# A new order of every engine's steps and another access pattern of the gate's product, in a kernel of a Mamba layer, quantised FFNs and a long convolution on eight cores

## The chip, the cores and the metric

One Trainium2 chip, one program on 8 cores. Each core computes a quarter of one of the two sequences. The metric is the device time in microseconds of the slowest core. The cores exchange nothing while they run.

## The reference

The input is x of shape (2, 2048, 128). Four layers follow, each `x = x + layer(layernorm(x))`, all in float32:

```
attn_a(u):  z, xBC, dt = split(u @ W_in);  xBC = silu(causal_conv4(xBC) + b)
            h_t = exp(dt A) h_(t-1) + dt x_t B_t;   y = h_t C_t + D x      (4 heads, 64 x 64 state)
            y = rmsnorm(y * silu(z)) @ W_out;   h = u + y
            return h + silu(rmsnorm(h) @ w1 + b1) @ w2 + b2
ffn(u):     6-bit values in blocks of 32, for u and the weight;  q(u) @ q(w).T + bias
attn_b(u):  irfft(rfft(u, 2L) * rfft(filter, 2L));   filter = gelu(pos @ W1 + b1) @ W2 + b2
ffn(u):     as above
```

## The kernel before

A core holds the whole sequence up to what it needs: 2048 tokens are 4 blocks of 512 (`NBK`), each block 4 chunks of 128 tokens (16 chunks, `C`), two chunks are a pair (8 pairs). A block's 512 tokens lie on 128 partitions by 4 rows a partition (`S` = 4): token 4p + s is row s of partition p. In the stage of attn_a the tokens lie along the free dimension in their order.

Work per pair: `project`, `project_bc` and `project_z` on TensorE, `raw` and the silus on ScalarE, `conv` on VectorE, `x_turn`, then `inputs` on GpSimd. Work per chunk: `decays` (a scan on VectorE), `decayed_c`, `products` on TensorE, `weigh` on VectorE, `state` and `scan` on TensorE, then `carry` and `collect` on VectorE; state(c) waits for carry and collect of chunk c - 1. `gate` multiplies YT (the scan's output) with ZT (silu of z) into GB.

GB is laid out as (partition, m, s, q): the remainder s of the token by 4 has 128 columns of its own, so that `rows_ss` and `rows_out` take the 128 tokens of one s as a contiguous stationary operand. So the gate turns the tokens' order (q s) into (s q).

Work per block, behind its four gates: `square` on ScalarE, `rows_ss` and `rows_out` on TensorE, `gate_norm` (VectorE), `gate_root` (GpSimd), `h_rows` (VectorE), `mean_squares` (ScalarE), `h_norm`, `h_root` (GpSimd), `make_hn` (ScalarE), `hn_turn`, `up` with `mlp_silu`, `down`, `mlp_out` (VectorE), `xhat`, fourteen `quant_step`s in two parts (slots DVE_QA and DVE_QB) and `quantised` (one half on GpSimd, one on VectorE), `q_turn`, `ffn`, `ffn_out`, `ffn_mean`, `variance3`, `ffn_root` (GpSimd), `norm3`, `block_dft`, `block_even`, `convolve` (two halves on VectorE). Each core also computes the filter's spectrum (`filter_first`, `filter_gelu`, `filter_second`, `filter_bias`, `filter_dft`, `filter_even`, `filter_spectrum`, `filter_quad`) in the gaps. At the end stand the inverse transform and the last ffn, outside the table.

Group 0 (chunks 0 to 3) and group 1 (the rest) have their decays made apart: `step_sums`, `step_sizes`, `decay_sums`, `group_decays`, `decay_turn`, `take_rows`; then SyncE stores the rows to memory and reads them back spread over the partitions (`read_rows`, four chunks ahead); behind group 0's first four reads it issues the late loads of weights (`late_loads`), which `weights` and `add_bias` wait for.

What sets the order: each engine runs one loop over slots t from -64 to 231 and issues, at each slot, the steps that the table of constants puts there (lines 269 to 357). A chunk's step with constant k is issued at slot k + 8c, a pair's at k + 16j, a block's at the slot in its tuple. Within a slot the order is that of the loop's lines. Each engine executes in that order, and semaphores make it wait for what it needs. So a slot is no time; only the order on an engine matters. TensorE also has `keep_warm` products ahead of the last spectra.

Of the kernel before, what the change touches and what calls it, by code (L numbers as in the profile page):

```python
# [63 lines left out]
def build(nc, x, w_in, conv_w, conv_b, dt_bias, a_log, d_param, norm_w, w_out, rms_w, mlp_w1, mlp_b1,  # L64
          mlp_w2, mlp_b2, f_w1, f_b1, f_w2, f_b2, q_w, q_b, masks, dft, idft, pos, pick, out):
    ctx = ExitStack()
    with ctx:
# [229 lines left out]
        ACT_BN = -8
        ACT_SQ = 18
        ACT_SX = -22
        ACT_RAW = -37  # L300
        ACT_SZ = -10
        ACT_SBC = -17
        ACT_UT = (-56, -6, -6, -6)
        ACT_ALOG = -40
        ACT_GROUP0 = (-46, -33, -25)
        ACT_GROUP = (-2, 14, 21)
        ACT_GELU = (-25, 0, 1, 2)
        ACT_WEIGHT = 31
        ACT_TURN = (53, 91, 125, 162)
        ACT_N3 = (112, 138, 197, 224)  # L310
        ACT_HAT = (70, 111, 138, 196)
        ACT_VAR2 = (70, 112, 154, 204)
        ACT_VAR3 = (102, 133, 190, 216)
        ACT_NORM = (48, 85, 122, 155)
        ACT_UP0 = (53, 92, 125, 189)
        ACT_UP1 = (54, 101, 127, 189)
        ACT_MS = (43, 78, 117, 145)
# [7 lines left out]
        DVE_CONVX = -24
        DVE_STATS = -17
        DVE_ROWS = -12
        DVE_GROUP0 = (-55, -29, -7)
# [11 lines left out]
        DVE_CONV0 = (131, 169, 211, 213)  # L340
        DVE_CONV1 = (134, 182, 212, 221)
        DVE_MLP = (66, 108, 135, 184)
        POOL_STATS = (-64, -18)
        POOL_WBC = -50
# [5 lines left out]
        POOL_MLP = (65, 95, 143, 176)  # L350
        POOL_LN3 = (108, 146, 187, 219)
        POOL_FFN = (67, 123, 154, 194)
        POOL_ROOT2 = (88, 142, 169, 198)
# [507 lines left out]

# [1052 lines left out]
```

## Time and profile before

| | us |
|---|---|
| median of 3 runs | 243.48 (243.3 to 245.88) |
| the profiled execution | 241.64 |
| its slowest core's span (core 2) | 239.7 |
| spans of the 8 cores | 234.6 to 239.7 |
| busy: TensorE / VectorE / ScalarE / GpSimd | 200.8 / 188.2 / 131.8 / 100.9 |

The profile is of one execution and shows the slowest core. A busy share is an average over stages that wait for different things, so the stages are read one by one. The span runs from the first to the last instruction of a core; the profiled execution's own time is 1.9 us longer.

### The profile page before, as it was taken

How to read it: one execution, taken by the hardware profiler on the slowest of the kernel's cores; microseconds unless marked ns; L12 is line 12 of the kernel's file. 1: busy time of each engine (PE TensorE's matmuls, PEld its weight loads, DVE VectorE, ACT ScalarE, POOL GpSimd, SP SyncE). 2: the span in 40 equal slices, each digit the busy share in tenths (PEclk: the TensorE clock that was granted, in tenths of full speed). 3: DMA queues.
4: the chain of work that ended last, by engine and by line, in shares of the span. 5: the costliest groups of instructions: out<-in, count | busy, mean ns of one | idle time of the engine just before them, and what ended most of it. 6: DMA issues, size and time to landing. Idle time of an engine off the chain costs nothing.

```text
span 239.7 us, 4285 instructions; the slowest of 8 cores (234.6 to 239.7 us)
## 1 busy us (share of the span) xinstructions
PE 200.8 (84%) x1335; PEld 162.9 (68%) x1335; DVE 188.2 (78%) x525; ACT 131.8 (55%) x385; POOL 100.9 (42%) x122
## 2 busy tenths in 40 slices
PE   0547879989898998699979999969987959978983
PEld 0424558568875785587856769848975859877883
DVE  2229562999899999637799998996884988799992
ACT  2025768798518562595649658656785637230031
POOL 6020330270497459692342974076247044200051
PEclk9999998899999999799979999985995886888887
DMA  4790496000059823112005400200000000000001
GB/s 129 188 220 12 122 144 144 0 0 3 8 167 124 108 55 80 32 35 52 16 1 84 51 0 4 87 1 0 3 1 0 3 1 0 0 3 0 0 1 44
DMA packets 13462, 11.53 MB, mean 48 GB/s; under 512 B 3712, under 2 KB 10048, under 8 KB 13376
## 3 DMA queue, kind: packets, MB, share of 16 engines
q1 hardware_dynamic: 12256, 11.19, 22.8%
q10 hardware_dynamic: 1184, 0.08, 0.4%
q8 instruction: 10, 0.16, 0.3%
q14 instruction: 12, 0.10, 0.1%
HBM read 10.93 MB, written 0.33 MB: 47 GB/s over the span
## 4 chain that ended last, share of the span: by engine, by line
PE 29%; DVE 26%; issue 16%; POOL 12%; ACT 8%; DMA 6%; SPq 1%; DVEq 0%; POOLq 0%; ACTq 0%
DMA FW<-in_L_attn_b_W_dram 6%; PE bank L1757 4%; DVE XC L743 3%; PE bank L1569 3%; PE bank L1717 3%; PE bank L1704 3%; PE bank L1740 3%; POOL WX L498 2%; PE bank L1502 2%; DVE ES L807 2%; DVE FILT L1001 1%; PE bank L1727 1%; DVE YT L844 1%; PE bank L1558 1%; DVE GB L857 1%
## 5 line engine op out<-in xcount | busy, mean ns | idle before, releaser
L1757 PE MATMUL bank<-MK 128*128 128x128 f32 x162 | 24.4, 320 | 5.0 <-DVE reg L895 2.7
L1757 PEld LDWEIGHTS bank<-MK 128*128 128x128 f32 x162 | 23.0, 230 | 6.3 <-DVE reg L895 2.9
L743 DVE SCALAR_TENSOR_TENSOR XC<-XR,CW,XC 128x256 f32<-128x256 f32 x48 | 23.0, 544 | 4.4 <-ACT XC L1166 4.4
L498 POOL TENSOR_TENSOR WX<-XN,DWT 128x512 f32<-128x512 f32 x8 | 12.6, 1581 | 31.4 <-ACT XN L1202 23.9
L807 DVE TENSOR_TENSOR_SCAN ES<-rows,MK 128x512 f32<-128x512 f32 x16 | 22.0, 1377 | 0.1
L1248 ACT ACTIVATE reg<-bank,B 128x256 f32<-128x256 f32 x32 | 14.2, 474 | 11.2 <-PE bank L1704 11.0
L1569 PE MATMUL bank<-UT,WBC 128*128 128x256 f32 x64 | 18.2, 435 | 0.0
L1704 PE MATMUL bank<-reg,W 128*128 128x256 f32 x64 | 18.1, 439 | 0.2
L1704 PEld LDWEIGHTS bank<-reg,W 128*128 128x128 f32 x64 | 13.7, 228 | 4.0 <-ACT reg L1248 0.5
L1569 PEld LDWEIGHTS bank<-UT,WBC 128*128 128x128 f32 x64 | 13.7, 221 | 3.1 <-issue 1.0
L1717 PEld LDWEIGHTS bank<-W,reg 128*128 128x128 f32 x128 | 15.3, 196 | 0.2
L1717 PE MATMUL bank<-W,reg 128*128 128x128 f32 x128 | 15.3, 279 | 0.0
L1133 ACT ACT_TABLE_LOAD x10 | 12.8, 1283 | 4.2 <-POOL ROWS L483 4.1
L1656 PE MATMUL bank<-CTE,HS 64*64 64x128 f32 x128 | 14.2, 299 | 0.0
L1653 PE MATMUL bank<-MT,XDT 128*64 128x128 f32 x128 | 13.7, 292 | 0.3
L953 DVE SCALAR_TENSOR_TENSOR X<-bank,rs,reg 128x128 f32<-128x128 f32 x20 | 5.9, 346 | 9.6 <-PE bank L1740 9.5
L826 DVE TENSOR_TENSOR MT<-ES,bank 128x512 f32<-128x512 f32 x16 | 10.9, 679 | 2.5 <-ACT BN L1209 2.5
L1558 PE MATMUL bank<-UT,WI 128*128 128x256 f32 x32 | 12.3, 523 | 0.6 <-ACT XN L1202 0.6
L857 DVE TENSOR_TENSOR GB<-YT,ZT 128x256 f32<-128x256 f32 x16 | 12.4, 776 | 0.0
L521 POOL TENSOR_TENSOR rgate<-gvar,NEGH 128x4 f32<-128x4 f32 x4 | 4.4, 1093 | 16.1 <-DVE gvar L865 16.1
L1502 PE MATMUL bank<-reg,FW 128*128 128x512 f32 x8 | 6.2, 866 | 5.3 <-DMA FW<-in_L_attn_b_W_dram 3.2
L1512 PE MATMUL bank<-MK,UN 128*128 128x128 f32 x16 | 2.9, 313 | 9.0 <-DVE UN L702 8.1
(199 smaller groups left out, 544.2 us busy)
## 6 DMA issues: line engine op xcount, KB each, us to landing
rows<-decay_rows SPq DMA_DIRECT2D x16, 256.0 KB, 5.2
rows<-decay_rows SPq DMA_DIRECT2D x32, 64.0 KB, 5.0
X<-in_tokens_dram SPq DMA_DIRECT2D x4, 256.0 KB, 7.3
reg<-in_pos_dram SPq DMA_DIRECT2D x1, 512.0 KB, 12.0
G<-in_dft_dram SPq DMA_DIRECT2D x1, 512.0 KB, 9.0
W<-in_L_attn_a_mlp_w_dram SPq DMA_DIRECT2D x2, 256.0 KB, 6.2
rows<-in_idft_dram SPq DMA_DIRECT2D x1, 512.0 KB, 3.6
WI<-in_L_attn_a_W_in_dram SPq DMA_DIRECT2D x1, 322.0 KB, 4.8
```

Of the source, the lines that this page charges most:

```text
L498: pool.tensor_tensor(flat(WX[:, u]), flat(XN[:, u]), wide(DWT, j), ALU.mult).then_inc(wx_ready, 1)
L743: ins = dve.scalar_tensor_tensor(out=dst, in0=XR[:, u, m, k:k + PT], scalar=CW[:, m, k:k + 1], in1=dst, op0=ALU.mult, op1=ALU.add)
L807: dve.tensor_tensor_scan(ES[:, :, :].rearrange("p h t -> p (h t)"), DAR[:, c % 4, :], IDENT4, 0.0, ALU.mult, ALU.add).then_inc(es_ready, 1)
L857: dve.tensor_tensor(GB[:, i % 2, :, :, k * P // S:(k + 1) * P // S], by_class(YT[:, c % 2]), by_class(ZT[:, c // 2 % 4, :, c % 2 * P:(c % ...
L1248: act.activation(H1T[:, u, f], UP_B[(FM * u + f) % 3], ACT.Silu, bias=B1[:, f:f + 1]).then_inc(h1_ready, 1)
L1558: mm = pe.matmul(X_B[:, m * PT:(m + 1) * PT], WI[:, DIN + m * P:DIN + (m + 1) * P], UT[:, cols], start=True, stop=True)
L1569: mm = pe.matmul(BC_B, WBC[:, k, :], UT[:, j * PT + k:(j + 1) * PT + k], start=(k == 0), stop=(k == TAPS - 1))
L1653: pe.matmul(y_of(hh), XDT[:, j % 2, e, hh, :], MT[:, c % 3, hh, :], start=True, stop=False)
L1656: mm = pe.matmul(y_of(hh), HS[n, c % 2, hh // 2], CTE[n, c % 2, hh // 2], start=False, stop=True)
L1704: pe.matmul(UP_B[k % 3], W1[:, f * P:(f + 1) * P], HNT[:, u], start=True, stop=True).then_inc(up_psum, 1)
L1717: mm = pe.matmul(OUT_B[:, s * D:(s + 1) * D], H1T[:, u, f, o:o + P], W2[:, f, :], start=(f == 0), stop=(f == FM - 1))
L1757: pe.matmul(bank[7][:, 0:P], IDENT, IDENT, start=True, stop=True)
```

## The change

Two things. First, 79 of the table's 88 constants get other values, so that steps of every engine are issued in another order. No step is added or removed: TensorE has 151, ScalarE 144, VectorE 166 and GpSimd 47 in the table, as before. SyncE's order is the same.

Second, the gate's product names its three operands in another order. Before, it walks (m, s, q): both inputs at a step of 4 elements, the output contiguous. After, it walks (m, q, s): both inputs contiguous, the output in runs of four elements 128 elements apart.

```
@@ the table, cut to the constants that the prediction speaks of
...
-        PE_SUMS0 = (-62, -36, -33)
-        PE_F1 = (-38, -6, 3, -23)
+        PE_SUMS0 = (-45, -24, -21)
+        PE_F1 = (-22, -8, -6, -17)
-        PE_X = -40
+        PE_X = -39
-        PE_SUMS = (-4, 12, 16)
+        PE_SUMS = (-4, 1, 9)
...
-        PE_FFN = (85, 121, 166, 208)
-        PE_DFT0 = (117, 143, 192, 214)
-        PE_DFT1 = (117, 150, 193, 227)
-        PE_SS = (45, 70, 111, 138)
-        PE_TURN = (55, 89, 126, 154)
-        PE_QUANT = (83, 120, 162, 197)
-        PE_ROWS = (45, 69, 110, 138)
+        PE_FFN = (91, 133, 160, 201)
+        PE_DFT0 = (115, 148, 189, 210)
+        PE_DFT1 = (122, 152, 208, 227)
+        PE_SS = (39, 69, 110, 147)
+        PE_TURN = (55, 88, 135, 159)
+        PE_QUANT = (84, 122, 159, 197)
+        PE_ROWS = (37, 70, 115, 147)
...
-        DVE_CTE = -7
-        DVE_GATED = 8
+        DVE_CTE = -10
+        DVE_GATED = 6
-        DVE_GROUP = (-7, -6, 19)
-        DVE_WEIGHTS = (19, 17)
-        DVE_FFN = (101, 130, 156, 199)
-        DVE_SELECT = (106, 146, 184, 216)
-        DVE_GATE = (43, 71, 114, 136)
-        DVE_HROWS = (47, 75, 116, 139)
-        DVE_QB = (70, 113, 150, 195)
-        DVE_NORM = (52, 81, 121, 148)
+        DVE_GROUP = (-4, -1, 15)
+        DVE_WEIGHTS = (0, 14)
+        DVE_FFN = (99, 121, 166, 198)
+        DVE_SELECT = (105, 126, 178, 225)
+        DVE_GATE = (42, 74, 114, 142)
+        DVE_HROWS = (44, 77, 115, 145)
+        DVE_QB = (71, 113, 162, 194)
+        DVE_NORM = (48, 81, 118, 164)
...
-        POOL_GATE = (43, 73, 122, 159)
-        POOL_NORM = (52, 87, 141, 159)
-        POOL_QUANT = (81, 125, 165, 197)
+        POOL_GATE = (37, 75, 117, 149)
+        POOL_NORM = (53, 84, 129, 158)
+        POOL_QUANT = (75, 126, 159, 194)
-        DVE_VF = (23, 23, 45, 53)
+        DVE_VF = (18, 21, 36, 53)
...
@@ gate(c)
-                by_class = lambda rows: rows.rearrange("p m (q s) -> p m s q", s=S)
-                dve.tensor_tensor(GB[:, i % 2, :, :, k * P // S:(k + 1) * P // S], by_class(YT[:, c % 2]),
-                                  by_class(ZT[:, c // 2 % 4, :, c % 2 * P:(c % 2 + 1) * P]), ALU.mult).then_inc(gate_ready, 1)
+                in_order = lambda rows: rows.rearrange("p m (q s) -> p m q s", s=S)
+                dve.tensor_tensor(GB[:, i % 2, :, :, k * P // S:(k + 1) * P // S].rearrange("p m s q -> p m q s"),
+                                  in_order(YT[:, c % 2]), in_order(ZT[:, c // 2 % 4, :, c % 2 * P:(c % 2 + 1) * P]), ALU.mult)\
+                    .then_inc(gate_ready, 1)
```

## Rows read from the trace of the kernel before

**Rows 1.** Cores: span and mean granted TensorE clock.
```profile
core 0: 234.6 us, clock 0.942
...
core 2: 239.7 us, clock 0.907
```

**Rows 2.** Core 2: length, PE, PEld, DVE, ACT, POOL busy, clock, DMA share, GB/s.
```profile
45.00:95.00 50.00, 46.72 (x371) 36.71 (x371) 48.61 (x97) 30.95 (x77) 28.72 (x36) 1.00 0.35 63
95.00:120.00 25.00, 22.19 (x150) 17.96 (x150) 15.99 (x47) 15.94 (x48) 13.85 (x18) 0.92 0.15 37
120.00:160.00 40.00, 37.09 (x285) 28.43 (x283) 38.82 (x100) 26.64 (x93) 20.54 (x19) 0.97 0.18 34
160.00:182.00 22.00, 18.52 (x115) 16.40 (x116) 18.07 (x64) 16.07 (x58) 11.85 (x15) 0.81 0.00 1
182.00:240.00 58.00, 47.50 (x296) 43.11 (x295) 45.34 (x145) 19.24 (x66) 14.60 (x19) 0.77 0.02 5
```

**Rows 3.** Two tiles' VectorE products: ns min/median/max, first and last start.
```profile
L857 DVE TENSOR_TENSOR GB<-YT,ZT x16: 599/623/1616, 46.5 to 161.5; 128x256 f32<-128x256 f32 x16
L816 DVE TENSOR_TENSOR CTE<-rows,CT x16: 388/396/1434, 33.4 to 152.1; 128x256 f32<-128x256 f32 x16
```

**Rows 4.** TensorE's instructions in time, the head: start us, length us, idle before.
```profile
16.93 2.08 PE L1502 MATMUL bank<-reg,FW 128*128 128x512 f32 x2 [3.24 <-DMA FW<-in_L_attn_b_W_dram]
...
21.07 1.92 PE L1558 MATMUL bank<-UT,WI 128*128 128x256 f32 x4
...
42.51 0.70 PE L1639 MATMUL bank<-WX,BN 128*64 128x128 f32 x4
```

**Rows 5.** ScalarE's instructions in time, the head.
```profile
17.24 1.01 ACT L1166 ACTIVATE XC<-bank,CB,CW 128x256 f32<-128x256 f32 x2
...
21.32 0.37 ACT L1347 ACTIVATE ROWS<-bank 16x255 f32<-16x255 f32 x1 [0.69 <-PE bank L1548]
```

**Rows 6.** GpSimd's instructions in time, the whole span.
```profile
42.18 1.27 POOL L587 TENSOR_TENSOR X<-X,B 128x512 f32<-128x512 f32 x1 [6.08 <-DMA QB<-in_L_ffn_bias_dram]
...
87.64 1.41 POOL L383 TENSOR_TENSOR VF<-AB 128x256 f32<-128x256 f32 x2 [0.17 <-DVE AB L781]
...
94.97 1.24 POOL L521 TENSOR_TENSOR rrms<-gvar,NEGH 128x4 f32<-128x4 f32 x1
...
156.90 1.01 POOL L521 TENSOR_TENSOR rgate<-gvar,NEGH 128x4 f32<-128x4 f32 x1 [7.25 <-DVE gvar L865]
```

**Rows 7.** VectorE's instructions in time, 44 to 64 us.
```profile
45.09 0.29 DVE L834 TENSOR_TENSOR HS<-HD_,bank 128x128 f32<-128x128 f32 x1 [0.25 <-issue]
...
45.30 0.60 DVE L844 SCALAR_TENSOR_TENSOR YT<-XC,DPC,bank 128x128 f32<-128x128 f32 x2
...
61.61 0.48 DVE L787 TENSOR_SCALAR WO<-WO,NW 128x128 f32<-128x128 f32 x2
...
62.01 0.48 DVE L788 TENSOR_SCALAR W<-W,RW 128x512 f32<-128x512 f32 x1
```

**Rows 8.** TensorE's instructions in time, 90 to 182 us.
```profile
96.99 1.02 PE L1690 MATMUL bank<-MK,reg 128*128 128x128 f32 x4 [2.14 <-ACT reg L1231]
...
160.84 1.11 PE L1727 MATMUL bank<-MK,XQ 128*128 128x128 f32 x4 [1.05 <-POOL XQ L580]
...
181.17 1.27 PE L1690 MATMUL bank<-MK,reg 128*128 128x128 f32 x4 [2.55 <-ACT reg L1231]
```

**Rows 9.** VectorE's instructions in time, 160 to 183 us.
```profile
164.11 0.35 DVE L953 SCALAR_TENSOR_TENSOR X<-bank,rs,reg 128x128 f32<-128x128 f32 x1 [1.95 <-PE bank L1740]
...
173.30 0.29 DVE L895 SCALAR_TENSOR_TENSOR reg<-bank,reg 128x128 f32<-128x128 f32 x1 [0.90 <-PE bank L1717]
...
178.27 0.74 DVE L1030 SCALAR_TENSOR_TENSOR XSEL<-X,PICK,XSEL 128x512 f32<-128x512 f32 x1
...
178.93 0.16 DVE L886 TENSOR_SCALAR gvar<-MS 128x4 f32<-128x4 f32 x1
...
181.48 0.72 DVE L926 TENSOR_TENSOR XQ<-QV,qs 128x256 f32<-128x256 f32 x1
```

More of the change, by code:

```diff
@@ L272, in build @@
         PE_BC = -18
-        PE_XTURN = -16
+        PE_XTURN = -15
         PE_G = -9
-        PE_Z = -11
-        PE_X = -40
-        PE_SUMS = (-4, 12, 16)
-        PE_UN = (-63, -15, -10, -8)
-        PE_SUMS0 = (-62, -36, -33)
-        PE_F1 = (-38, -6, 3, -23)
-        PE_F2 = (7, 10, 10, 17)
-        PE_FILTER = (14, 18, 19, 20, 29, 30, 33, 49)
-        PE_FFN = (85, 121, 166, 208)
-        PE_DOWN1 = (61, 110, 136, 182)
-        PE_DFT0 = (117, 143, 192, 214)
-        PE_DFT1 = (117, 150, 193, 227)
@@ L287, in build @@
-        PE_SS = (45, 70, 111, 138)
-        PE_TURN = (55, 89, 126, 154)
-        PE_QUANT = (83, 120, 162, 197)
-        PE_UP0 = (57, 94, 127, 171)
-        PE_UP1 = (59, 106, 131, 179)
-        PE_DOWN0 = (59, 108, 135, 179)
-        PE_ROWS = (45, 69, 110, 138)
-        PE_WEIGHT = 26
-        ACT_XN = -12
-        ACT_HD = -2
[L297 to L317, printed above, removed]
@@ L318, in build @@
-        ACT_QUANT = (83, 121, 171, 215)
+        PE_Z = -13
+        PE_X = -39
+        PE_SUMS = (-4, 1, 9)
+        PE_UN = (-61, -10, -10, -7)
+        PE_SUMS0 = (-45, -24, -21)
+        PE_F1 = (-22, -8, -6, -17)
+        PE_F2 = (5, 7, 13, 18)
+        PE_FILTER = (13, 19, 20, 22, 25, 26, 26, 47)
+        PE_FFN = (91, 133, 160, 201)
+        PE_DOWN1 = (62, 110, 146, 185)
+        PE_DFT0 = (115, 148, 189, 210)
+        PE_DFT1 = (122, 152, 208, 227)
+        PE_SS = (39, 69, 110, 147)
@@ new lines, in build @@
+        PE_TURN = (55, 88, 135, 159)
+        PE_QUANT = (84, 122, 159, 197)
+        PE_UP0 = (58, 92, 137, 167)
+        PE_UP1 = (58, 106, 140, 172)
+        PE_DOWN0 = (58, 108, 145, 184)
+        PE_ROWS = (37, 70, 115, 147)
+        PE_WEIGHT = 35
+        ACT_XN = -14
+        ACT_HD = -2
+        ACT_BN = -9
+        ACT_SQ = 15
+        ACT_SX = -18
+        ACT_RAW = -39
+        ACT_SZ = -13
+        ACT_SBC = -18
+        ACT_UT = (-58, -17, -17, -10)
+        ACT_ALOG = -48
+        ACT_GROUP0 = (-40, -25, -22)
@@ L319, in build @@
+        ACT_GROUP = (-2, 3, 9)
+        ACT_GELU = (-21, -4, 0, 0)
+        ACT_WEIGHT = 37
+        ACT_TURN = (51, 86, 124, 175)
+        ACT_N3 = (112, 141, 198, 227)
+        ACT_HAT = (66, 109, 139, 196)
+        ACT_VAR2 = (69, 117, 152, 196)
+        ACT_VAR3 = (106, 126, 193, 222)
+        ACT_NORM = (47, 81, 123, 174)
+        ACT_UP0 = (51, 92, 124, 190)
+        ACT_UP1 = (51, 100, 124, 192)
+        ACT_MS = (46, 78, 116, 141)
+        ACT_QUANT = (81, 119, 184, 208)
         DVE_CARRY = 3
@@ L320, in build @@
         DVE_COLLECT = 3
-        DVE_DECAYS = -7
-        DVE_CTE = -7
-        DVE_GATED = 8
+        DVE_DECAYS = -8
+        DVE_CTE = -10
+        DVE_GATED = 6
         DVE_WEIGH = -5
[L325 to L328, printed above, removed]
-        DVE_GROUP = (-7, -6, 19)
-        DVE_FB = (10, 12, 15, 23)
-        DVE_WEIGHTS = (19, 17)
-        DVE_FFN = (101, 130, 156, 199)
-        DVE_LN3 = (103, 134, 171, 207)
-        DVE_SELECT = (106, 146, 184, 216)
@@ L335, in build @@
-        DVE_GATE = (43, 71, 114, 136)
-        DVE_HROWS = (47, 75, 116, 139)
-        DVE_QA = (67, 113, 138, 185)
-        DVE_QB = (70, 113, 150, 195)
-        DVE_NORM = (52, 81, 121, 148)
[L340 to L344, printed above, removed]
-        POOL_IN = -8
-        POOL_BIAS = (3, 17, 105, 144)
-        POOL_VF = (33, 37, 48, 66)
-        POOL_GATE = (43, 73, 122, 159)
@@ L349, in build @@
-        POOL_NORM = (52, 87, 141, 159)
[L350 to L353, printed above, removed]
-        POOL_QUANT = (81, 125, 165, 197)
-        DVE_VF = (23, 23, 45, 53)
-        ACT_FEVEN = (20, 22, 36, 39)
-        ACT_EVEN = (119, 149, 214, 228)
+        DVE_CONVX = -25
+        DVE_STATS = -19
+        DVE_ROWS = -16
+        DVE_GROUP0 = (-40, -32, -16)
+        DVE_GROUP = (-4, -1, 15)
@@ new lines, in build @@
+        DVE_FB = (8, 10, 11, 16)
+        DVE_WEIGHTS = (0, 14)
+        DVE_FFN = (99, 121, 166, 198)
+        DVE_LN3 = (102, 128, 179, 204)
+        DVE_SELECT = (105, 126, 178, 225)
+        DVE_GATE = (42, 74, 114, 142)
+        DVE_HROWS = (44, 77, 115, 145)
+        DVE_QA = (69, 112, 145, 190)
+        DVE_QB = (71, 113, 162, 194)
+        DVE_NORM = (48, 81, 118, 164)
+        DVE_CONV0 = (124, 175, 209, 222)
+        DVE_CONV1 = (129, 180, 216, 226)
+        DVE_MLP = (65, 111, 131, 182)
@@ new lines, in build @@
+        POOL_STATS = (-63, -28)
+        POOL_WBC = -31
+        POOL_IN = -8
+        POOL_BIAS = (-1, 24, 106, 122)
+        POOL_VF = (27, 28, 45, 70)
+        POOL_GATE = (37, 75, 117, 149)
+        POOL_NORM = (53, 84, 129, 158)
+        POOL_MLP = (68, 88, 141, 163)
+        POOL_LN3 = (106, 143, 187, 201)
+        POOL_FFN = (79, 130, 147, 188)
+        POOL_ROOT2 = (102, 129, 182, 200)
+        POOL_QUANT = (75, 126, 159, 194)
+        DVE_VF = (18, 21, 36, 53)
+        ACT_FEVEN = (9, 20, 28, 31)
@@ L359, in chunk @@
+        ACT_EVEN = (113, 150, 202, 230)
         def chunk(t, first, c0):
```

## The prediction

> **What bounds the kernel now.** I read the cores first [rows 1]. The time is the slowest core's. Core 2 has a span of 239.7 us in an execution of 241.64 us, 1.9 us lie around the span. Core 0 does the same work in 234.6 us, at a mean granted clock of 0.942 against 0.907.
>
> Next the stretches of core 2 [rows 2]. From 45 to 95 us VectorE is busy 48.61 of 50 us and TensorE 46.72 of 50; from 120 to 160 us 38.82 and 37.09 of 40. These are the two stretches of the scan over chunks. VectorE has nearly no slack there, TensorE little. From 95 to 120 us VectorE falls to 15.99 of 25, since TensorE does the first block's MLP. From 160 us on no engine is full: what counts is the chain from one block's product to the next step, through ScalarE, GpSimd and VectorE. So a microsecond off VectorE is worth most of itself in the two scan stretches and little elsewhere, and after 160 us the order of short steps decides.
>
> The change has two parts that I cost apart: the gate's access pattern, and the new slots. I listed each engine's steps by slot for both tables and compared the neighbours. Most neighbours stay; only a swap that puts a step behind another engine's answer, or frees it from one, is worth a term.
>
> **Part 1, the gate's product.** Now both operands are read at a step of 4 elements (16 bytes) and written contiguously; after it both are read contiguously and the output is written at a step of 128 elements (512 bytes) inside runs of 4. Sixteen products of 256 elements have a median of 0.623 us. The nearest contiguous product of the same size, the one that makes CTE, has 0.396 [rows 3]. The difference, 0.227 us, is what strided operands cost. No row shows VectorE writing at such a step. Bounds: free writes give 0.396 us, a gain of 0.227 each; a write that costs as much as both strided reads gives 0.623, no gain; twice that would be a loss of 0.227 each. I take the free end, since one strided stream is left of two and the write lets the next element go on, but with a clear chance for the middle. Thirteen of the sixteen gates lie in the two dense stretches: 13 x 0.227 = 2.95 us; TensorE is 93% busy there too, so I count 0.7 of it: **-2.1 us**, between +2.1 and -2.95.
>
> The trace shows a price of 0.227 us on strided reads [rows 3]. The Trainium skill (Advanced Engine Details and Errata, SBUF Cachelines) says that SBUF has 16-byte lines, that two hits on a line are needed to hide its latency, and that another line at each access costs time. Its wording is "accesses", not reads. By that rule the new writes, each 512 bytes from the last, pay too and the gate stays near 0.62 us. That is the first rival below.
>
> **Part 2a, the head.** Three moves on TensorE: decay_sums(0) goes ahead of filter_first(0), project(1) goes ahead of it as well, and project_bc(0) goes ahead of filter_first(3). Before, the decay sums stood behind filter_first(0), which waited 3.24 us for a load [rows 4]. Now they are done early, but decay_turn(0) stands behind project(1) and filter_first(0): ScalarE's raw(0) ends at 18.25 us [rows 5], plus 1.92 us for project(1) and 2.08 for filter_first(0) [rows 4], plus some 0.6 for the turn, gives 22.85 against 21.32 for the start of the row copy [rows 5]. So the rows leave for memory 1.5 us later, and all of SyncE's later loads with them, since they are queued behind. The last of these released GpSimd at 42.18 [rows 6], now at about 43.7. That matters because weights() moves on VectorE from slot 19 to ahead of carry(0): it now waits for that load. Its three scalings take 0.48 + 0.48 us with their overlap some 0.9 [rows 7], which puts carry(0) at about 44.5, against 45.09 before [rows 7]. TensorE is there in time: its first state product was at 42.51 [rows 4], its queue has one filter product more ahead of it (1 us) and waits less. Gain at carry(0) 0.6 us; and the 0.9 us of weights() no longer lie in the dense stretch. weigh(0) and decays(1) also run while VectorE would wait. Sum **-1.5 us**, between 0 and -2.5.
>
> **2b, block 0's norm.** Before, TensorE waited 2.14 us at 96.99 for the normed rows [rows 8], whose root stood on GpSimd behind filter_quad(2) until 94.97 [rows 6]. Now filter_spectrum(2) and h_norm(0) come earlier on VectorE, but GpSimd does gate_root(0) ahead of inputs(3), so both wait for the sums of squares, and quad(2) follows: root 1.0, inputs 2.1 (two products of some 1.04), quad 7.3 [rows 6]. That puts h_root(0) 10.4 us behind the sums; TensorE has 10.7 us of work in between instead of about 10. The hole shrinks by some **0.8 us**, bounds 0 and -2.7. Had inputs(3) missed its product there would be a new wait, but it has 3 us and needs 2.
>
> **2c, the end of the scan.** Before, gate_root(2) stood on GpSimd ahead of quantised(1) and waited till 156.90 for the sums of block 2 [rows 6], since TensorE made these after the last chunk's products. So the quantised rows came at 160.8, and TensorE waited 1.05 us at 160.84 [rows 8]. Now rows_ss(2) precedes state(14), the root is early, and block_dft's second half fills TensorE behind scan(15). I take the 1.05 us and a part of the smaller waits: **-1.2 us**, bounds 0 and -2.
>
> **2d, ffn_out(1) ahead of carry(15).** VectorE was idle 1.95 us ahead of ffn_out(1) at 164.11 [rows 9] and had done carry, collect and gate of chunk 15 before it. Now these three (0.29, 0.60 and 0.62 us [rows 3, 7]) follow, as does select(1), 0.74 us [rows 9]: together 2.2 us of work behind ffn_out(1) and ahead of mlp_out(2), which waited 0.90 us for TensorE at 173.30 [rows 9]. With the overlap of pipelined starts 1.75 - 0.90: **+0.85 us**, bounds 0 and +1.3.
>
> **2e, h_norm(3) behind the rest of quantised(2).** Before, h_norm(3) ran at 178.93, straight behind h_rows(3) and select(1), and the last six quantising steps after it, to 182.20 [rows 9]. Even so TensorE waited 2.55 us for hn_turn(3) at 181.17 [rows 8]. Now the steps come first. They took 3.1 us beside GpSimd and I count 2.6 without it; select(1) is gone from there, 0.66 us. h_norm(3) moves by +2.0 us. Behind it are queued h_root(3), then GpSimd's half of quantised(2), ScalarE's hn(3), and on TensorE hn_turn(3), q_turn(2), ffn(2) and all of block 3's MLP. The covering work is none: TensorE already waits there. **+2.0 us**, bounds +1 and +2.6.
>
> The queues: ScalarE's table loads stay ten in both orders, since each visit to another table has the same neighbours in number. SyncE reads the decay rows four chunks ahead behind decays(c) and decayed_c(c); decayed_c comes up to three slots earlier, decays one, so nothing there comes later but the 1.5 us of 2a, which decays(0) does not feel: VectorE reaches it later than the rows land.
>
> The other moves (later-half steps that keep their neighbours, block_dft(2)'s second half behind ffn(3), variance2(3) ahead of norm3(2)) I cost at nothing: VectorE is still busy with block 2's spectrum when their answers come. If that cover is gone they cost up to 1 us.
>
> **Sum.** -2.1 - 1.5 - 0.8 - 1.2 + 0.85 + 2.0 = -2.75 us. The profiled execution would take 241.64 - 2.75 = 238.9 us. The median of the runs shown is 243.48, so I forecast 243.48 - 2.75 = **240.7 us**. The bounds of the unknown terms span -9 to +6 if all fell together, -6 to +1 if they are mixed. About 1% (2.4 us) is what a measurement of this kernel can tell from no change.
>
> **Rivals.** *The gate is no cheaper.* Strided writes take the strided reads' price. For it: the 0.227 us [rows 3]; against it: one stream instead of two. The other terms stay: -0.65, **242.8 us**.
>
> *The slow clock goes too.* Core 2 lies 5.1 us behind core 0 [rows 1], and mean clock from 160 to 182 us is 0.81, where core 2 had waited for GpSimd just before. If 2b and 2c close those waits, TensorE keeps its 2.4 GHz through the MLPs and some 4 of the 5.1 us come on top: **236.7 us**. Against it: from 182 us on the clock is 0.77 as well, at a place that stays.
>
> *The tail is paid and the scan gains nothing* (slower). Place: TensorE's wait for hn_turn(3). All that VectorE saves before 160 us ends in waits for TensorE, which has 93% of both dense stretches to itself, and 2d and 2e bring +2.85 at their full price. It decides as soon as scan(15) ends less than 0.5 us earlier than before. 243.48 + 2.85 = **246.3 us**.
>
> **How the numbers follow.** Forecast 0.38, gate no cheaper 0.22, clock too 0.20, tail alone 0.20. Faster by over 1% (below 241.05) is the clock case, two thirds of the forecast and a little of the gate case: 0.48. Within 1%: the rest of the forecast and most of the gate case, 0.30. Slower: nearly all of the last, a little of the second: 0.22. The range holds the forecast, the gate case and most of both outer ones: 235.5 to 246.8.
>
> **What would show it.** The gate's median at 0.40 or at 0.62 us. carry(0) near 44.5 us, behind weights(). h_root(0) behind quad(2) with a TensorE hole of 1 to 2 us. The root of block 2's gate before the quantised rows of block 1. VectorE's carry(15) after ffn_out(1). A wait of hn_turn(3) above 4 us. It would be wrong if the scan stretches wait somewhere that I have not seen, as each of some 500 steps has a new neighbour or time, or if the clock falls elsewhere.

## The result and the profile after

The change makes the kernel slower. After it the median of 5 runs is 254.35 us (249.71 to 254.74), beside it the kernel before has 243.94 us. The ratio is 1.030, 95% interval 1.020 to 1.039. In some executions the cores of one die run at a lower granted clock and take longer; the ratio leaves these out, so it is below that of the two medians, and of run e5 below, whose profile is such an execution, die 0 alone (cores 0 to 3) is read. I had forecast 240.7 us, range 235.5 to 246.8: wrong side, outside the range. The profiled execution took 249.71 us, 8.1 more than that of the kernel before.

The cores of the kernel after [rows 1]:

```profile
core 2: 247.6 us, clock 0.922
...
core 6: 242.0 us, clock 0.914
core 7: 247.7 us, clock 0.915
```

The mean clock of the eight cores is 0.923, before it was 0.930. Where it fell is said below. The stretches of core 7 [rows 2]:

```profile
45.00:95.00 50.00, 43.82 (x327) 34.60 (x327) 44.47 (x88) 27.34 (x74) 23.86 (x30) 0.93 0.25 57
95.00:120.00 25.00, 22.44 (x146) 18.14 (x145) 14.92 (x39) 14.81 (x44) 15.98 (x22) 0.86 0.18 49
120.00:160.00 40.00, 35.81 (x270) 27.51 (x269) 39.59 (x101) 25.00 (x79) 15.73 (x16) 0.93 0.11 34
160.00:182.00 22.00, 19.44 (x135) 16.91 (x134) 14.66 (x54) 12.71 (x48) 11.31 (x13) 0.89 0.00 1
182.00:248.00 66.00, 47.88 (x325) 42.81 (x324) 50.22 (x165) 25.40 (x92) 18.33 (x24) 0.89 0.02 5
```

From 45 to 95 us VectorE is now idle for 5.5 us and TensorE for 6.2, against 1.4 and 3.3 on core 2 before. The gate [rows 3]:

```profile
L857 DVE TENSOR_TENSOR GB<-YT,ZT x16: 597/612/1675, 45.4 to 175.7; 128x256 f32<-128x256 f32 x16
```

0.612 us against 0.623, where the contiguous product that makes CTE has a median of 0.420 on this core: the strided write costs what the two strided reads did. That agrees with the rule of the Trainium skill (Advanced Engine Details and Errata, SBUF Cachelines) that another line at each access costs time.

**Where the time went.** One core's trace mixes the change with each core's own scatter, so I took milestones on all eight cores and averaged them: the first product of state(0), (4), (8), (15), the sums of block 3 (rows_ss(3)), hn_turn(3), and the end. The first column is the time of state(0), the last the span, the others are the lengths between (0-4 is from state(0) to state(4)), us:

```
kernel                     state(0)  0-4   4-8   8-15  15-ss3 ss3-hn hn-end  span
before                       41.3   32.0  35.1  48.7   13.5    8.5   58.1   237.2
after                        39.1   34.1  37.6  50.2   15.3   11.2   57.6   245.1
e1 gate only                 41.7   32.0  34.6  50.2   12.7    8.4   57.7   237.3
e2 order only                40.1   34.9  37.6  48.4   15.4   12.5   57.2   246.1
e3 block steps old           40.4   34.6  34.9  56.5   13.1    8.2   57.7   245.4
e4 block 0 old               39.3   36.4  34.7  52.0   13.3   12.5   58.2   246.4
e5 conv(2) late (cores 0-3)  40.8   32.9  37.5  50.0   15.3   11.3   57.4   245.2
e6 norm(0) behind            39.9   36.4  35.2  49.7   15.3   11.9   57.6   246.0
e7 h_norm(3) first           40.4   35.2  36.3  50.0   15.3    9.9   57.7   244.8
e8 scan end                  40.4   35.7  36.9  48.2   15.4   11.5   57.8   245.9
e9 four repairs              39.7   33.0  35.3  48.4   15.4    9.2   57.2   238.2
e10 five repairs             40.0   33.0  35.5  48.4   14.6    8.0   57.4   236.9
e11 before, conv(2) beside   41.9   33.6  35.4  49.2   13.4    8.4   57.8   239.7
e12 before, new head         43.3   32.7  34.6  48.9   13.1    8.4   57.8   238.8
e13 e10, old gate            41.0   32.8  36.1  47.6   14.8    8.1   57.4   237.8
e14 e10 again                39.8   32.8  35.5  48.3   14.6    8.1   57.3   236.4
e15 e10, weights() back      41.0   34.9  35.2  48.6   14.6    8.0   57.2   239.5
```

After minus before: -2.2 at state(0), then +2.1, +2.5, +1.5, +1.8, +2.7, -0.5: +7.9 us. Only the head and, by half a microsecond, the tail gain.

Each line is one execution, so it matters how well a stretch repeats. e14 is e10 once more, and every stretch is within 0.2 us. e1 has the order of before: its stretches agree within 0.8 us, but for 8-15, which is 1.5 longer. So the +1.5 of 8-15 is not clear by itself. The steps from state(13) to state(15) are steadier: 16.6 to 16.9 us in the four kernels with the old scan (before, e1, e11, e12), 18.0 after. State(0) comes at 39.1 to 41.0 us in the thirteen profiles with the new head and at 41.3 to 41.9 in three with the old one (before, e1, e11), so the head's gain is nearer 1.5 us than 2.2.

**The clock.** The mean granted clock of the cores fell from 0.94 to 0.85 in chunks 4 to 8 and from 0.98 to 0.75 between rows_ss(3) and hn_turn(3), and rose from 0.86 to 0.92 behind that. At the lower of the two levels the same product takes longer: rows_out(2) has 1.95 us on every core before and 3.62 on five cores after, on core 7 behind a wait of 1.30 us (shown below). So part of the loss comes through the clock, behind the new waits; no run tells how much. It isn't the whole: e10 below has 0.85 in chunks 4 to 8 as well, and takes 35.5 us there.

**Chunks 0 to 4.** VectorE of core 7, then its GpSimd, then TensorE:

```profile
41.81 1.60 DVE L787 TENSOR_SCALAR WO<-WO,NW 128x128 f32<-128x128 f32 x2 [1.03 <-DMA QB<-in_L_ffn_bias_dram]
43.33 0.48 DVE L788 TENSOR_SCALAR W<-W,RW 128x512 f32<-128x512 f32 x1
43.72 0.28 DVE L834 TENSOR_TENSOR HS<-HD_,bank 128x128 f32<-128x128 f32 x1
...
45.81 5.03 DVE L743 SCALAR_TENSOR_TENSOR XC<-XR,CW,XC 128x256 f32<-128x256 f32 x6
```

```profile
46.22 1.35 POOL L498 TENSOR_TENSOR WX<-XN,DWT 128x512 f32<-128x512 f32 x1 [3.09 <-ACT XN L1203]
47.53 1.22 POOL L499 TENSOR_TENSOR XDT<-XN,DT 128x512 f32<-128x512 f32 x1
48.71 1.45 POOL L587 TENSOR_TENSOR X<-X,B 128x512 f32<-128x512 f32 x1
```

```profile
53.40 1.16 PE L1602 MATMUL bank<-FW,reg 128*128 128x128 f32 x8 [3.31 <-DVE FILT L771]
```

The head came out nearly as forecast: carry(0) at 43.72 us behind weights(). But conv(2) takes 5.03 us, where it had 2.46 on core 2 before, since GpSimd's inputs(1) and bias(0) now start inside it. TensorE waits 3.31 us for the filter's product queued behind it on VectorE. In the kernel before, on core 2, GpSimd came as conv(2) ended:

```profile
46.99 2.46 DVE L743 SCALAR_TENSOR_TENSOR XC<-XR,CW,XC 128x256 f32<-128x256 f32 x6
49.44 1.98 POOL L498 TENSOR_TENSOR WX<-XN,DWT 128x512 f32<-128x512 f32 x1 [6.00 <-ACT XN L1202]
```

After, conv(2) kept 2.44 us on cores 3 to 6, and there chunks 0 to 4 take 32.8 us in the mean; on the other four it has 3.2 to 5.0 us, and they take 35.5. Work of VectorE beside GpSimd is nothing new: the eight convs of a core sum to 23.2 us before and 23.7 after (mean of the cores). Before, conv(4) and conv(6) had some 3.3 us each; now they have 2.4, and conv(2) has the contention, with TensorE waiting behind it. A further 1.2 us lies between state(2) and state(4), 17.6 us on every core after and 16.4 on every core before. Its cause stays open.

**Chunk 5.** TensorE and VectorE of core 7:

```profile
81.01 2.78 PE L1681 MATMUL bank<-WO,GB 128*128 128x128 f32 x16
...
83.71 0.44 PE L1640 MATMUL bank<-WX,BN 128*64 128x128 f32 x4
```

```profile
87.86 0.16 DVE L866 TENSOR_SCALAR gvar<-bank 128x4 f32<-128x4 f32 x1 [2.98 <-PE bank L1669]
87.96 0.29 DVE L834 TENSOR_TENSOR HS<-HD_,bank 128x128 f32<-128x128 f32 x1
```

rows_out(0) stands ahead of state(5), and gate_norm(0) waits 2.98 us for the sums (L1669), with carry(5) behind it. State(5) starts 8.2 us after state(4) in the mean of the cores, 5.0 before.

**The end.** TensorE [rows 8], VectorE [rows 9] and GpSimd [rows 6] of core 7:

```profile
153.36 1.84 PE L1669 MATMUL bank<-ONES,SQ 128*128 128x1 f32 x16
...
158.67 2.04 PE L1750 MATMUL bank<-reg,G 128*128 128x128 f32 x8 [1.30 <-ACT reg L1293]
160.50 3.62 PE L1681 MATMUL bank<-WO,GB 128*128 128x128 f32 x16
164.05 0.70 PE L1640 MATMUL bank<-WX,BN 128*64 128x128 f32 x4
...
179.31 1.92 PE L1669 MATMUL bank<-ONES,SQ 128*128 128x1 f32 x16 [2.12 <-ACT SQ L1217]
...
190.00 1.28 PE L1691 MATMUL bank<-MK,reg 128*128 128x128 f32 x4 [3.46 <-ACT reg L1232]
```

```profile
159.58 0.42 DVE L927 TENSOR_TENSOR XQ<-QV,qs 128x256 f32<-128x256 f32 x1
160.02 0.16 DVE L866 TENSOR_SCALAR gvar<-bank 128x4 f32<-128x4 f32 x1
...
164.36 1.13 DVE L879 SCALAR_TENSOR_TENSOR reg<-bank,rgate,UN 128x128 f32<-128x128 f32 x4 [2.81 <-PE bank L1681]
...
169.92 0.35 DVE L954 SCALAR_TENSOR_TENSOR X<-bank,rs,reg 128x128 f32<-128x128 f32 x1 [3.70 <-POOL reg L571]
...
175.72 0.61 DVE L857 TENSOR_TENSOR GB<-YT,ZT 128x256 f32<-128x256 f32 x1
...
187.63 0.42 DVE L927 TENSOR_TENSOR XQ<-QV,qs 128x256 f32<-128x256 f32 x1
187.97 0.16 DVE L887 TENSOR_SCALAR gvar<-MS 128x4 f32<-128x4 f32 x1
```

```profile
160.26 1.01 POOL L521 TENSOR_TENSOR rgate<-gvar,NEGH 128x4 f32<-128x4 f32 x1 [5.90 <-DVE gvar L866]
...
166.30 1.02 POOL L521 TENSOR_TENSOR rrms<-gvar,NEGH 128x4 f32<-128x4 f32 x1 [2.43 <-DVE gvar L887]
...
168.55 1.27 POOL L571 TENSOR_TENSOR reg<-reg,QB 128x512 f32<-128x512 f32 x1
```

State(15) stands behind 1.30 us of waiting and 3.62 of row products. VectorE's h_rows(2) (L879) waits 2.81 us for the same products, with h_norm(2) behind it. So GpSimd's h_root(2) at 166.30 waits too, and ffn_residual(1) (L571) is queued behind h_root(2). ffn_out(1) on VectorE idles 3.70 us for it, and carry(15) and gate(15) come after. So the sums of block 3 wait 2.12 us for ScalarE's square of that gate. hn_turn(3) waits 3.46 us, h_norm(3) being behind the quantising steps.

### The profile page after: what moved, and what is told of

Its sections match the earlier page's. It is cut to its first block, busy times and chain, and to the rows that moved or that the text cites. A ratio compares the mean times of both kernels' runs of the same rounds, so it can differ in the third digit from the quotient of the medians.

```text
span 247.7 us, 4287 instructions; the slowest of 8 cores (242.0 to 247.7 us)
## 1 busy us (share of the span) xinstructions
PE 199.5 (81%) x1335; PEld 161.4 (65%) x1335; DVE 189.8 (77%) x525; ACT 132.2 (53%) x385; POOL 97.1 (39%) x122
## 4 chain that ended last, share of the span: by engine, by line
issue 26%; POOL 21%; DVE 19%; PE 16%; ACT 9%; DMA 5%; ACTq 1%; POOLq 0%; DVEq 0%
DMA CBC<-in_L_attn_a_conv_b_dram 5%; ACT L1134 3%; DVE XC L743 2%; PE bank L1705 2%; POOL VF L383 2%; PE bank L1741 2%; POOL rrms L521 2%; PE bank L1559 2%; POOL VF L385 2%; POOL rs L521 2%; DVE FILT L1002 1%; PE bank L1718 1%; POOL VF L514 1%; PE bank L1570 1%; POOL XDT L499 1%
## 5 line engine op out<-in xcount | busy, mean ns | idle before, releaser
L743 DVE SCALAR_TENSOR_TENSOR XC<-XR,CW,XC 128x256 f32<-128x256 f32 x48 | 26.2, 614 | 2.2 <-ACT XC L1167 2.2
L1758 PE MATMUL bank<-MK 128*128 128x128 f32 x162 | 21.7, 294 | 7.1 <-DVE reg L896 3.4
L1758 PEld LDWEIGHTS bank<-MK 128*128 128x128 f32 x162 | 20.4, 206 | 8.4 <-DVE reg L896 3.6
L498 POOL TENSOR_TENSOR WX<-XN,DWT 128x512 f32<-128x512 f32 x8 | 9.6, 1197 | 34.4 <-ACT XN L1203 34.4
L1705 PE MATMUL bank<-reg,W 128*128 128x256 f32 x64 | 17.1, 425 | 0.0
L1570 PE MATMUL bank<-UT,WBC 128*128 128x256 f32 x64 | 15.8, 390 | 0.0
L1570 PEld LDWEIGHTS bank<-UT,WBC 128*128 128x128 f32 x64 | 12.0, 194 | 1.5
L1340 ACT ACTIVATE HD_<-HS,ETOT 128x64 f32<-128x64 f32 x32 | 9.3, 342 | 6.8 <-DVE HS L834 6.7
L1750 PE MATMUL bank<-reg,G 128*128 128x128 f32 x64 | 9.8, 309 | 2.9 <-ACT reg L1293 2.9
L1681 PE MATMUL bank<-WO,GB 128*128 128x128 f32 x64 | 11.6, 358 | 0.0
## 6 DMA issues: line engine op xcount, KB each, us to landing
reg<-in_pos_dram SPq DMA_DIRECT2D x1, 512.0 KB, 11.2
```

Of the source, the lines that this page charges most:

```text
L743: ins = dve.scalar_tensor_tensor(out=dst, in0=XR[:, u, m, k:k + PT], scalar=CW[:, m, k:k + 1], in1=dst, op0=ALU.mult, op1=ALU.add)
L1570: mm = pe.matmul(BC_B, WBC[:, k, :], UT[:, j * PT + k:(j + 1) * PT + k], start=(k == 0), stop=(k == TAPS - 1))
L1705: pe.matmul(UP_B[k % 3], W1[:, f * P:(f + 1) * P], HNT[:, u], start=True, stop=True).then_inc(up_psum, 1)
L1758: pe.matmul(bank[7][:, 0:P], IDENT, IDENT, start=True, stop=True)
```

## The experiments

Ratios are to the kernel before, run beside it on the same chip, 95% interval in brackets.

**e1 and e2: one part each.** e1 is the kernel before with the new gate; e2 the kernel after with the old one:

```diff
-in_order = lambda rows: rows.rearrange("p m (q s) -> p m q s", s=S)
+by_class = lambda rows: rows.rearrange("p m (q s) -> p m s q", s=S)
```

> The kernel before with only the gate's new access pattern, every slot old. Theory A (the order costs the time, the gate's form nothing): the gate keeps 0.60 to 0.63 us, the time is that of before within 0.5 us (0.998 to 1.002). Theory B (the strided write loads the memory beside it, so that the convolution's steps, 0.614 against 0.544 us, and GpSimd's become longer): +3 to +7 us with the old order too.

> The kernel after with only the gate's old access pattern, every slot new. Theory A: as after, about +7 us over before (1.025 to 1.035). Theory B: the order alone gives at most +3 us, or the gain of 0.65 us that the prediction's other terms add up to.

e1: 0.9973 [0.9929, 1.0017]. e2: 1.0428 [1.0384, 1.0472]. The order costs the time. Theory B is out: the new pattern alone costs nothing in the whole (the 1.5 us more in 8-15 lie in the one step from state(10) to state(11), 8.3 against 6.7 us). In e2 the loss is in the same stretches as in after, but for 8-15.

**e3 and e4: half the order back.** e3 has the old values in all 40 tables of the blocks' steps (the diff shows one), e4 in the first entry of each alone, which is block 0's (here 45).

```diff
-PE_ROWS = (37, 70, 115, 147)
+PE_ROWS = (45, 69, 110, 138)
...
```

> The kernel after, with the slots of all steps of the four blocks (norms, MLPs, spectra, quantising, on every engine) put back; the head, the loads, the filter products, the scan's own steps and the gate stay new. Theory A1 (the head gains 2 to 3 us, the blocks' steps lose 10): about -2.5 us against before, 241.5 (0.985 to 0.995). Theory A2 (the new periodic slots of the scan lose it, chunk 4 to 5 for instance, where a step of 6 to 9 us stands against 4.8 to 6.4): as after, +5 to +8 us.

> The kernel after, with the slots of block 0's steps alone put back (gate_norm(0) behind weigh(6), rows_out(0) behind state(5), gate_root(0) behind inputs(3), ScalarE's silu around hd(7), and so on). Theory A1: the step of +4 us at chunk 5 goes, 250.3 (about 4 us below after, 1.010 to 1.017 of before); the +2 at the last chunk and the +2.5 to hn_turn(3) stay. Rival (time saved in block 0 runs into waits for other things later on, since block 0 has slack up to 120 us): as after, within 1 us.

e3: 1.0358 [1.0306, 1.0410]; e4: 1.0365 [1.0325, 1.0405]. Both gains failed to come, and the table shows why the halves mislead. Stretch 4-8 and the end are healed in e3 (34.9, 13.1, 8.2), yet 8-15 takes 56.5 us. A mix of two orders has queues of its own: in e3's core 2 ScalarE's square stood ahead of x_hat and waited for TensorE's sums, and VectorE and then TensorE waited for ScalarE. ScalarE, VectorE and TensorE:

```profile
163.10 0.63 ACT L1217 ACTIVATE SQ<-GB 128x512 f32<-128x512 f32 x1 [1.97 <-PE bank L1669]
```

```profile
164.34 0.42 DVE L666 TENSOR_REDUCE qs<-XH 128x8 f32<-128x256 f32 x1 [3.68 <-ACT XH L1258]
```

```profile
166.73 3.76 PE L1750 MATMUL bank<-reg,G 128*128 128x128 f32 x16 [3.73 <-ACT reg L1293]
```

e4 heals 4-8 with block 0's steps alone (34.7 us). But its 8-15 grows to 52.0, and its 15-ss3 is 13.3 although ffn_out(1) still stands ahead of carry(15): what a place costs depends on what came before it. So A1 was neither shown nor refuted by the totals; from here on I moved single steps and read the stretch.

**e5 to e8: one place each, in the kernel after.**

e5:

```diff
-for j in pair(t, DVE_CONVX, 0):
+for j in [j for j in range(PAIRS) if t == DVE_CONVX + 2 * STEP * j + 5 * (j == 2)]:
```

> The kernel after, with conv(2) alone five slots later on VectorE, behind weigh(2), when GpSimd is through inputs(1) and bias(0). Theory C (two engines beside each other: conv(2) takes 2.4 to 5.0 us and decays(2) 1.2 to 2.3, by core, as GpSimd's three products start some 0.5 to 1.6 us into it, TensorE then waits 3.3 us for the filter and runs on at the slow clock): all cores show conv(2) at about 2.45 us, chunks 0 to 2 last 14 to 15 us everywhere instead of 13.5 to 19, and the slowest core gains 2 to 3 us (0.988 to 0.992 of after). Rival (VectorE is late at chunk 4 anyway, by the filter work put ahead of carry(2)): no gain beyond 0.5 us, chunk 4 starts where it did.

e6:

```diff
-PE_ROWS = (37, 70, 115, 147)
+PE_ROWS = (39, 70, 115, 147)
...
-DVE_GATE = (42, 74, 114, 142)
+DVE_GATE = (43, 74, 114, 142)
```

> The kernel after, with gate_norm(0) one slot later on VectorE (behind carry(5) and weigh(6) instead of ahead of them) and rows_out(0) two slots later on TensorE (behind state(5) and scan(5), not ahead). Theory D (carry(5) stands 3 us behind a wait for sums that TensorE makes after scan(5), and state(5) behind 2.8 us of row products at the slow clock): the step from chunk 4 to 5 falls from 8.2 (mean of the cores) to about 6, 5 to 6 gains a little, chunk 8 starts 2 to 3 us earlier, total -2 us. Rival (block 0's norm comes as much later as the scan earlier, TensorE waits for it at the end of chunk 7): chunk 8 starts where it did and the total is the same.

e7:

```diff
-DVE_NORM = (48, 81, 118, 164)
+DVE_NORM = (48, 81, 118, 161)
```

> The kernel after, with h_norm(3) ahead of the last steps of quantised(2) on VectorE, as it was before. The prediction's term 2e is +2.0 us: hn_turn(3) should come 2 to 2.7 us earlier after rows_ss(3) (8.5 to 9.2 us, mean of the cores, against 11.2) and the whole 2 us less. Rival (h_norm(3) waits for something else, square(7) or GpSimd's root): under 0.7 us.

e8:

```diff
-PE_ROWS = (37, 70, 115, 147)
+PE_ROWS = (37, 70, 110, 147)
...
-POOL_FFN = (79, 130, 147, 188)
+POOL_FFN = (79, 124, 147, 188)
```

> The kernel after, with two steps of the end of the scan back at their old neighbours: rows_out(2) ahead of state(14) on TensorE, ffn_residual(1) ahead of quantised(1) and h_root(2) on GpSimd. Theory E (rows_out(2) stands behind the second half's spectrum product, and VectorE's ffn_out(1) waits 3.7 us for GpSimd): chunk 15 starts 1 to 2 us earlier, ffn_out(1) waits less than 1 us, total -2 to -3 us. Rival (it only moves the 1.95 us wait that stood there before): -0.5 to 0 us.

Ratios: e5 1.0236 [1.0149, 1.0323], e6 1.0360 [1.0297, 1.0423], e7 1.0362 [1.0297, 1.0427], e8 1.0418 [1.0352, 1.0484]. By these alone no repair is told from the kernel after. The stretches tell more. The comparison is with the kernels that lack the same repair:
- e5, 0-4: 32.9 us against 34.1 to 36.4 (mean 35.5 of after, e2, e4, e6, e7, e8), -2.6. conv(2) has 2.46 us on every core. Theory C holds. That it is the contention and not conv(2)'s place shows in the six kernels without the repair: on the 10 of their 48 cores where conv(2) kept 2.44 to 2.46 us, chunks 0 to 4 take 32.9 us in the mean, on the others 36.2.
- e6, 4-8: 35.2 against 36.3 to 37.6 (mean 37.2 of after, e2, e5, e7, e8), -2.0. The step to chunk 5 falls from 8.2 to 6.2 us, but the next one grows from 7.4 to 10.4: the sum is what counts. Theory D, for its two steps together; neither was moved alone.
- e7, ss3-hn: 9.9 against 11.2 to 12.5 (mean 11.8 of after, e2, e4, e5, e6, e8), -1.9. The prediction's +2.0, with its place.
- e8, 8-15: 48.2 against 48.4 to 50.2 (mean 49.7 of after, e2, e5, e6, e7), -1.5, but e2 has 48.4 without the repair. The steps from state(13) to state(15) settle more: 15.9 to 16.1 us in the six kernels with the repair (e8, e9, e10, e13, e14, e15), 17.2 to 18.0 in five without it (after, e2, e5, e6, e7), though e4 has 16.3. ffn_out(1) still waits for GpSimd (3.0 to 3.2 us on all cores of e9), so only half of theory E holds.

**e9 and e10: together.** e9 is e5 to e8 in one kernel; e10 adds:

```diff
-DVE_FFN = (99, 121, 166, 198)
+DVE_FFN = (99, 127, 166, 198)
...
-DVE_SELECT = (105, 126, 178, 225)
+DVE_SELECT = (105, 127, 178, 225)
```

> The kernel after with the edits of the four runs before together: conv(2) behind weigh(2), gate_norm(0) and rows_out(0) behind carry(5) and scan(5), h_norm(3) ahead of the rest of quantised(2), rows_out(2) ahead of state(14) and ffn_residual(1) ahead of quantised(1). Theory F (the loss is the sum of four places that don't touch each other): by the mean over the cores -2.6 us in chunks 0 to 4, -1.9 in 4 to 8, -2.0 in 8 to 15, -1.7 from rows_ss(3) to hn_turn(3), -8 in all: mean span 238 instead of 246, ratio to before 0.998 to 1.010. Rival (what is saved at one place is lost at the next, since the four steps each ran into other waits): more than half of it comes back, ratio 1.02 or more.

> As the four repairs, and ffn_out(1) and select(1) behind carry(15), collect(15) and gate(15) on VectorE. The prediction's term 2d is +0.85 us; by theory F, in which square(7) and the sums of block 3 wait for gate(15), the stretch from state(15) to rows_ss(3) falls from 15.3 us (mean of the cores) to 13.5 and the whole by 1.8 us more: mean span 236, ratio 0.990 to 1.002. Rival (mlp_out(2) needs the place and waits): 0 to +1 us.

e9: 1.0043 [1.0013, 1.0072]; e10: 0.9920 [0.9880, 0.9959], 241.23 us median of 12. The four take 6.9 of the 7.9 us off the mean span, the fifth 1.3 more, and 3.0 of the slowest core's time (0.0123 of 242.8). **e10 is faster than both kernels**, than the one before by 0.8%, and e14 repeats it. Its core 0 near the end, TensorE:

```profile
164.35 0.66 PE L1728 MATMUL bank<-MK,XQ 128*128 128x128 f32 x4 [1.09 <-POOL XQ L580]
...
183.11 1.02 PE L1691 MATMUL bank<-MK,reg 128*128 128x128 f32 x4 [2.55 <-ACT reg L1232]
```

The waits of 1.09 and 2.55 us are those of before [rows 8], 1.05 and 2.55: the end is nearly the old one again (22.6 us from state(15) to hn_turn(3), 22.0 before).

**e11: the contention made, in the kernel before.** conv(2) one slot later:

```diff
-for j in pair(t, DVE_CONVX, 0):
+for j in [j for j in range(PAIRS) if t == DVE_CONVX + 2 * STEP * j + (j == 2)]:
```

> The kernel before, with conv(2) alone one slot later on VectorE, behind decays(2) and CTE(2), so that it lies beside GpSimd's inputs(1) and bias(0); nothing else changed. Theory C: conv(2) takes 4 to 5 us instead of 2.46 on most cores, TensorE waits 2.5 us longer for the filter, chunks 0 to 4 last 2 to 3 us longer (34 to 35 us instead of 32.0). Rival (the long conv(2) is a matter of the new kernel's other traffic): 2.5 us, no change.

1.0073 [1.0036, 1.0109]. conv(2) has 5.0 us on all eight cores; core 7's VectorE and TensorE:

```profile
49.36 5.04 DVE L743 SCALAR_TENSOR_TENSOR XC<-XR,CW,XC 128x256 f32<-128x256 f32 x6
```

```profile
55.85 1.16 PE L1601 MATMUL bank<-FW,reg 128*128 128x128 f32 x8 [2.15 <-DVE FILT L771]
```

0-4 grows by 1.6 us, less than the 2 to 3 I expected. So the contention costs in the old order too, with nothing else moved.

**e12: the new head on the old order.** The head's tables (PE_SUMS0, PE_X, ACT_ALOG, ACT_GROUP0, ACT_GELU, DVE_GROUP0, DVE_STATS, POOL_STATS, POOL_WBC, the first and last of PE_F1, the first of PE_UN and ACT_UT), and the new gate:

```diff
-PE_SUMS0 = (-62, -36, -33)
+PE_SUMS0 = (-45, -24, -21)
```

> The kernel before with the new gate and the new slots of the head alone (first projections, sums, decay turn, filter_first(0) and (3), gelu, the step and decay groups, GpSimd's first roots, and the projections of x one slot later). Theory G (the head is the new order's one gain, 1.5 us at state(0) in the mean of the cores): state(0) at 39.5 to 40.2 us instead of 41.3 to 41.7, the rest as before, ratio 0.990 to 0.996. Rival (the gain is eaten by conv(2) beside GpSimd here too, as inputs(1) moves against it): chunks 0 to 4 last over 33.5 us and the ratio is 1.00 or more.

1.0001 [0.9965, 1.0036], state(0) at 43.3 us, later than before. Theory G fell for these tables. In e12 as in before VectorE makes the later step sizes ahead of weigh(0), which starts at 39.9 us on core 4 of before, 41.2 of e12 and 34.5 of after. The table DVE_GROUP, which moves them, wasn't among those of e12 and was not tried alone, nor was the new place of weights().

**e13 to e15: two terms left.** e13 is e10 with the old gate (the edit of e2), e14 is e10 once more, and e15 is e10 with:

```diff
-DVE_WEIGHTS = (0, 14)
+DVE_WEIGHTS = (19, 14)
```

> The kernel with the five repairs and the gate's old access pattern. Prediction's part 1 (gain of 2.1 us): 1.000 of before. Traces (GB's product 0.60 to 0.62 us in both forms, and the first run alone at 0.9973): within 0.7 us of the five repairs with the new pattern, 0.990 to 0.996. The order-only run against after (1.043 to 1.030, on different chips) would mean 3 us: 1.004.

> The kernel with the five repairs once more, as the partner of the run beside it on the same chip: 0.988 to 0.996 of before, as it was.

> The five repairs, and weights() on VectorE back from ahead of carry(0) to its old place behind carry(2), its three scalings in the dense stretch. Prediction's part 2a (they don't lie in the dense stretch any more, carry(0) still gains 0.6 us): this undoing costs 0.9 us, carry(0) 0.1 to 0.5 us earlier. Rival (ahead of carry(0) they wait for the late load at 40 to 43.5 us and take 2.1 us instead of 0.95 beside GpSimd's bias product): carry(0) starts 1.5 to 2.5 us earlier, chunks 0 to 4 last 0.9 us longer, and the whole gains 0.5 to 1.5 us.

e13: 0.9949 [0.9912, 0.9987]; e14: 0.9922 [0.9888, 0.9955]; e15: 1.0099 [1.0068, 1.0130]. The gate's form gives 0.0027 here, 0.0027 in e1: some 0.65 us, each time less than its interval, so not shown apart from zero. The 3 us between e2 and after, which ran on different chips, are not the gate's. weights() back costs 0.0177, 4.3 us of the slowest core; in the stretches 0-4 grows by 1.9 us, and state(0) is 1.0 later for no reason that the edit gives (e13 has 41.0 too). The 1.9 us aren't only the work that was moved: in the dense stretch the three scalings take 1.56 us beside GpSimd, where they had 0.87 before, and conv(3) behind them has 4.70 us on every core, 4.16 in e10. So e15 is in part the two engines beside each other once more. The rival of e15 is wrong, though its row is nearly right (1.8 to 2.0 us for the three scalings beside GpSimd on seven cores of e10): carry(0) came only 0.2 us earlier (43.3 against 43.5, mean of the cores).

## Why the prediction was wrong

- **Part 1, -2.1 us:** the step "free writes" failed. A strided write costs what the reads cost (0.612 and 0.623 us), so the term should have been near zero. Measured are some -0.65 us, not apart from zero; VectorE's next instruction starts 0.44 us after the gate's instead of 0.53, which would fit. 1.4 us of the miss.
- **2a, head, -1.5 us:** carry(0) was forecast 0.6 us earlier and came 0.9 earlier in the mean of the cores (42.7 us, 43.6 before), though 43.0 to 44.3 in eleven other profiles with weights() ahead of it. Putting weights() back costs more than the 0.9 us counted for it, in part by contention (e15). What failed is the end of the term: I moved VectorE's and ScalarE's steps and didn't ask beside which GpSimd step each would now run. Chunks 0 to 4 grew by 2.1 us in the run shown, 3.5 in the mean of six profiles in which conv(2) isn't repaired; e5 takes 2.6 of them back, and e11 makes 1.6 of them in the old order. The 0.9 left fits the longer way from state(2) to state(4), whose cause is open.
- **2b, block 0's norm, -0.8 us:** h_root(0) came 10.4 us after gate_root(0) (98.46 and 88.10 on core 7), as worked out, but TensorE's hole at hn_turn(0) was 2.56 us there, not 1 to 2. What failed is that the term looked at GpSimd alone. gate_norm(0) had moved ahead of carry(5) on VectorE and rows_out(0) ahead of state(5) on TensorE, and I listed neither: carry(5) stood behind a wait of 2.98 us for the sums, and state(5) behind 2.78 us of row products. Chunks 4 to 8 cost +2.5, of which e6 gives 2.0 back.
- **2c, end of the scan, -1.2 us:** the step "rows_ss(2) precedes state(14), the root is early" failed. The sums were done at 155.20, but VectorE's gate_norm(2), which hands them to GpSimd, stands behind block 1's quantising steps and came at 160.02. It stood there before too: sums done at 154.86, gate_norm(2) at 156.66. So the old wait for the root, which I read as one for TensorE's sums, was one for VectorE's queue, and the root gained only 1.0 us against state(14) (160.26 after 155.13, 156.90 after 150.75). The spectrum product ahead of state(15) waited 1.30 us, and rows_out(2) stood between the two, unlisted. 8-15 is +1.5, its last two steps alone +1.3, not -1.2.
- **2d, +0.85 us:** right in sign, too small. I let mlp_out(2)'s 0.90 us absorb it; the price is in gate(15), square(7) and rows_ss(3), and ffn_out(1)'s own wait grew to 3.70 us because ffn_residual(1) had moved behind h_root(2) on GpSimd, a move that I hadn't listed. Repair: 2.0 us of the mean from state(15) to hn_turn(3).
- **2e, +2.0 us:** right, 1.9 us (e7), though the wait of hn_turn(3) was 3.46 us and not above 4.
- **The rivals:** "the gate is no cheaper" was right for the gate. "The tail is paid and the scan gains nothing" had the right place, but the scan didn't gain nothing, it lost 6 us after state(0). "The slow clock goes too" came in part: behind hn_turn(3) the clock rose from 0.86 to 0.92, but the stretch is only 0.5 us shorter, while the clock fell in chunks 4 to 8, one of the signs of being wrong that the prediction names.

The error of method: the terms were waits that I saw in the old trace and that the new order would close. An order tuned to its own waits has few to close; what a new one adds are waits where the old trace shows none, and I had no term for them.

## What to carry to other kernels

When steps are reordered, go through every engine's queue and ask of each step that can wait what now stands behind it; that, not the waits of the old trace, is where the loss comes from. When the whole doesn't resolve an edit, average milestones over the cores and read the one stretch that it touches, once you know how far that stretch repeats. And undo single steps: half an order put back is a third order with faults of its own.
